# Expert stage of a graph network with a mixture of experts: table entries in registers, eight tiles per load

**Trace summary.** The page is one execution under the profiler, slowest core; times in us unless marked ns, Lnnn a source line. Parts: engine busy times, 40 slices in busy tenths (PEclk is TensorE's granted clock), DMA queues, the critical chain, the costliest instruction groups (busy, mean ns, idle before and its releaser), DMA issues.

```text
span 1315.8 us, 27900 instructions
## 1 busy us (share of the span) xinstructions
PE 1185.3 (90%) x7797; PEld 824.0 (63%) x7797; DVE 732.0 (56%) x1502; ACT 372.1 (28%) x725; POOL 200.9 (15%) x244
## 2 busy tenths in 40 slices
PE   5798999999999999999999999988999359889880
PEld 3686776665666666666666666655666248777770
DVE  7888999973444344432543444325555756555555
ACT  2675656550000000001221111111111224444443
POOL 2000000000121111111000000001111224555540
PEclk8998999999999999999999999989999559999995
DMA  6110011014433344323330333112433111222257
GB/s 159 42 51 24 25 37 31 30 41 117 102 91 86 71 99 100 88 57 90 128 122 28 107 104 103 40 30 82 118 113 116 36 33 58 74 78 74 78 151 207
DMA packets 76316, 105.99 MB, mean 81 GB/s; under 512 B 12929, under 2 KB 61880, under 8 KB 76108
## 3 DMA queue, kind: packets, MB, share of 16 engines
q1 hardware_dynamic: 62500, 72.44, 18.5%
q0 software_dynamic: 11376, 25.55, 8.4%
q10 hardware_dynamic: 2356, 6.93, 2.1%
HBM read 76.99 MB, written 37.49 MB: 87 GB/s over the span
## 4 chain that ended last, share of the span: by engine, by line
PE 68%; DVE 11%; issue 10%; DMA 4%; POOL 2%; DVEq 2%; ACT 1%; another core or an unknown queue 1%; ACTq 0%; SPq 0%; POOLq 0%
PE ps L1718 41%; PE ps L1696 7%; PE ps L1850 5%; PE ps L1834 5%; PE ps L1664 4%; DVE v_b L1086 3%; PE ps L1764 2%; PE ps L1632 1%; POOL v_a L737 1%; DMA h_ring<-h_dram 1%; DMA v_b<-xs_dram,v_a 1%; PE ps L1820 1%; DMA y_dram<-adj,v_a 1%; DMA adj<-y_dram 1%; PE ps L1804 1%
## 5 line engine op out<-in xcount | busy, mean ns | idle before, releaser
L1718 PE MATMUL ps<-v_a,adj 125*125 125x512 f16 x1375 | 297.3, 379 | 0.0
L1718 PE MATMUL ps<-v_b,adj 125*125 125x512 f16 x1250 | 270.2, 379 | 2.0 <-DVE v_b L1111 2.0
L1718 PEld LDWEIGHTS ps<-v_a,adj 125*125 (+1 forms) x1375 | 187.6, 136 | 109.0
L1718 PEld LDWEIGHTS ps<-v_b,adj 125*125 x1250 | 170.6, 136 | 101.4 <-issue 2.5
L1093 DVE SCALAR_TENSOR_TENSOR t_hi<-ps,cinv,t_hi 125x256 f32<-125x256 f32 x125 | 60.4, 483 | 236.1 <-ACT t_hi L848 236.1
L848 ACT ACTIVATE t_hi<-ps,cinv 125x256 f32<-125x256 f32 x125 | 59.2, 474 | 455.4 <-PE ps L1718 396.7
L1086 DVE TENSOR_TENSOR v_b<-v_b 125x2560 f16<-125x2560 f16 x125 | 180.3, 1487 | 7.1 <-PE ps L1664 6.5
L1764 PE MATMUL ps<-v_b,adj 125*125 125x512 f16 x625 | 143.4, 389 | 4.9 <-DVEq L1279 3.0
L823 ACT ACTIVATE adj<-ps 125x625 f32 (+1 forms) x125 | 112.2, 906 | 66.8 <-PE ps L1664 65.9
L1834 PE MATMUL ps<-v_b,adj 128*128 128x128 f16 x1344 | 117.2, 223 | 8.6 <-issue 7.1
L1696 PE MATMUL ps<-v_a,adj 125*125 125x512 f16 x500 | 123.4, 380 | 0.0
(11 more groups left out here) (254 smaller groups left out, 953.6 us busy)
## 6 DMA issues: line engine op xcount, KB each, us to landing
h_ring<-h_dram SPq DMA_DIRECT2D x125, 125.0 KB
v_a<-L_ffn_W SPq DMA_DIRECT2D x32, 256.0 KB, 3.6
v_b<-L_ffn_W SPq DMA_DIRECT2D x32, 256.0 KB, 3.4
adj<-w_dram SPq DMA_DIRECT2D x16, 512.0 KB, 4.9
w_dram<-w_hi SPq DMA_DIRECT2D x32, 128.0 KB, 1.9
hx_dram<-h_dram POOLq DMA_DIRECT2D x25, 125.0 KB, 2.5
hx_dram<-x POOLq DMA_DIRECT2D x25, 125.0 KB, 3.3
hx_dram<-L_gnn_b_out POOLq DMA_DIRECT2D x25, 125.0 KB, 4.1
```

The lines of the kernel that those rows point to most:

```text
L1718: last = te.matmul(ps[0:NP, u, :], of_tile(adj[0:NP, 0:ADJ], i, u, a * NP, NP), source[:, a, :], start=(a == 0), stop=(a == T - 1))
```

**Starting point.**

| what | value |
| --- | --- |
| median of three runs | 1317.78 us (1315.79 to 1319.9) |
| the profiled execution's own time | 1317.61 us |
| its span in the trace | 1315.8 us |
| expert stage, first L1834 matmul to last L1850 matmul begun | 1077.8 to 1283.7 us |
| TensorE busy in 1100 to 1260 us | about 18 us of every 20 |
| last 30 us, combining and storing | VectorE, ScalarE, DMA |

**Reference program.**

```python
xn = (x - mu) * rsqrt(var + EPS) * gamma + beta
top_vals, top_idx = top_k(xn @ Wr + br, 2)
w = softmax(top_vals)
for e in range(8):
    h = gelu(xn @ W1[e] + b1[e])             # 256 -> 512
    y = y + (h @ W2[e] + b2[e]) * w_full[:, e, None]   # 512 -> 256
x = x + y
```

**Change tried.** One load instruction call now names eight neighbouring entries of a table and returns eight register values, which serve eight tiles. `FU` is 8 and the number of tiles is 56, so each table is loaded seven times per engine instead of 56 times. On TensorE and VectorE the next load stands where the load for the next tile stood, but only in every eighth tile. On ScalarE it stands ahead of the last tile of a group, whose own entry is taken out before.

```diff
@@ def loaded(table, most):
             def load(j, eng):
                 _, values = nc.values_load_multi_w_load_instructions(
-                    table[0:1, j:j + 1], engines=[eng.engine], min_val=0, max_val=most,
+                    table[0:1, j:j + FU], engines=[eng.engine], min_val=0, max_val=most,
                     skip_runtime_bounds_check_because="a minimum with it made the table")
-                return values[0]
+                return values
             return load
@@ ScalarE, expert stage
-            e = experts(0, act)
+            of_group = experts(0, act)
             for j in range(FT):
-                e_next = experts(j + 1, act) if j + 1 < FT else None
+                e = of_group[j % FU]
+                if (j + 1) % FU == 0 and j + 1 < FT:
+                    of_group = experts(j + 1, act)
                 tile(j, e)
-                e = e_next
@@ def ffn_tiles(eng, count, unroll, lag, tables, steps, transposed, hidden, result):
-    entries = {0: [load(0, eng) for load in tables]}
+    entries = {}
+
+    def load_group(j):
+        for k, entry in enumerate(zip(*(load(j, eng) for load in tables))):
+            entries[j + k] = entry
+    load_group(0)
     transposed(0)
     transposed(1)
     for j in range(count + lag):
...
             if j < count:
                 hidden(j, b, *entries[j])
-            if b == 0 and j + 1 < count:
-                entries[j + 1] = [load(j + 1, eng) for load in tables]
+            if b == 0 and (j + 1) % unroll == 0 and j + 1 < count:
+                load_group(j + 1)
         entries.pop(j - lag, None)
```

**Effect.** The kernel needs nearly the same time, 0.26% more.

The kernel after takes 1320.01 us in the median against 1316.09 us before (42 runs of each). The ratio is 1.0026, with a 95% interval of 1.0019 to 1.0033: by the ratio the change makes the kernel 3.4 us slower (the two medians lie 3.9 us apart). The profiled execution of the kernel after took 1319.25 us, with a span of 1317.3 us, that of the kernel before 1317.61 us, so these two traces lie only 1.6 us apart.

The account below looks back on a forecast made before the run. TensorE was taken to bound the expert stage. Of 7.6 us of small holes there, removing 49 of 56 loads would return 6.6 us, cut to 4.5 us; the forecast was 1313.3 us, range 1309.0 to 1319.0 us.

Parts of the forecast that it names:

- The step that failed: Expert stage: TensorE bounds it, busy 18.08 of 20 us, so what ScalarE and VectorE save should be worth almost nothing.
- the small holes on TensorE: Second layer, L1850: weight loads wait on "issue" nearly once a tile; matmuls lose 7.0 us in 190 us, 7.6 in the stage.
- a load of eight entries may last longer than one of one: Register loads on TensorE: one of the reasons for taking 4.5 us instead of 6.6 us as the gain.
- 4.5 us in the sum: Gain left from 6.6 us of TensorE holes, after irregular holes, longer loads and new waits for gather or gelu.
- the irregular holes in the first layer: TensorE at L1834: fewer holes, up to 1.2 us, no table loaded; looked like instructions running dry, left as they are.
- The way to a loss that the prediction named: TensorE: one call costs eight loads, stalling some 2 us every eighth tile, giving 1320 us; slower by over 0.3% had 0.11.

**Why the prediction was wrong.**

The prediction was 1313.3 us, with a range of 1309.0 to 1319.0 us. Measured were 1320.01 us, a ratio of 1.0026 (1.0019 to 1.0033) to the kernel before.

**The main cause** is VectorE's part of the change: its two loads of one entry in every tile became two loads of eight entries in every eighth tile. With the whole change made except that VectorE again loads both tables in every tile, the kernel takes 1312.57 us, a ratio of 0.9979 (0.9967 to 0.9992). VectorE's part alone thus costs 0.47%, some 6 us. The same test on ScalarE gives 1.0027, so its loads don't matter.

**The step that failed** is the sentence that what the change takes from ScalarE and VectorE should be worth almost nothing, since VectorE is busy only 11 of 20 us. It weighed VectorE's busy time and not what its pace does to the others. Each of VectorE's results releases a scatter on GpSimd, and a gather follows it 1.3 us later. Where two scatters began at most 3.0 us apart, which I call bunched, TensorE then stalled in steps of 0.75 us, with no semaphore between its matmuls. There were 12 such pairs in the trace after against 7 before, all followed by stalls. The stalls (idle times of more than 0.45 us before a weight load, between 1085 and 1275 us, other than waits for gathers) rose from 11.8 to 28.1 us, and with VectorE's loads put back they are 14.6 us.

**Which half of VectorE's part does it** isn't separated. One half is that the short loads are gone: they kept a result at least 0.95 us from the start of the operation before it, and it is 0.67 us without them. The other is the two eight-entry loads, 2 x 0.61 us in one place. They hold up the result of every eighth tile, by about 1 us in five of six cases, and the next scatter follows close behind. All six pairs at these tiles are bunched after the change and one of them before; at the other tiles it is 6 before and 6 after. The stalls right behind these six pairs rose from 1.8 to 7.9 us, so the long loads have a visible share, though the stalls elsewhere rose from 10.1 to 20.2 us too. A run with the short loads left out and no long ones, or with the long ones spread over the group, would have told.

**Whether the spacing matters** was tested by setting it directly. With the full change and a useless operation of 0.58 us on GpSimd after each scatter, no two scatters were closer than 3.0 us between 1090 and 1262 us, the stalls fell from 28.1 to 8.7 us and the ratio to the kernel before was 0.9984 (0.9970 to 0.9999) against 1.0026. With an operation of 0.93 us it was 5.8 us of stalls and 0.9983 (0.9969 to 0.9997). VectorE's long loads were in place both times, so what they cost comes through what follows them. Idle time moved to waits for gathers (4.8 us after the change, 14.6 and 20.0 us here), so not all of the drop in stalls need be due to the spacing: a TensorE that waits elsewhere also demands fewer instructions.

**What was right** is the reading of the small holes on TensorE as register loads. The idle times of at most 0.45 us before its weight loads fell from 15.4 to 2.8 us. The prediction also allowed that a load of eight entries may last longer than one of one: it took 0.602 us against 0.302 us.

**What was mis-sized** is what that is worth: 4.5 us in the sum. With the change on TensorE alone the kernel took 1314.33 us (0.9993, 0.9980 to 1.0005), within the noise of no gain. Between the two kernels that group on VectorE and ScalarE, TensorE's part moves the ratio from 1.0037 to 1.0026, 1.4 us, and the intervals overlap. The time freed in the small holes is mostly spent again: with the change on TensorE alone they fell from 15.4 to 3.6 us, but stalls rose from 11.8 to 15.0 us and waits for gathers from 3.7 to 8.7 us. Why they rose isn't shown. The other way round, a second load a tile on TensorE, 17.0 us in sum, cost only 5 us (1.0076 against 1.0037), and stalls fell from 20.4 to 7.2 us.

The same slip stands in the step on the irregular holes in the first layer, "where no table is loaded; they look like the stream of instructions running dry, and I leave them as they are". Idle times of this kind, long and with "issue" as the releaser, were the part of the profile that the change moved most. The way to a loss that the prediction named was a load that costs eight times as much and stalls TensorE 2 us at every eighth tile. The time it gave, 1320 us, is the measured one, but by luck: the load on TensorE cost twice as much, and grouping there costs nothing. The loads in one place that may cost something are VectorE's.

**Placement of the code** was a rival that wasn't tried by itself. TensorE's own instructions are the same in the full change and in the kernel with VectorE put back, and their stalls are 28.1 and 14.6 us, so a change in TensorE's program isn't needed. Where the instructions lie in memory wasn't controlled in any run.

**What stays open** is how a bunch of scatters and gathers reaches TensorE. It isn't the bytes of the gathers: with half of them the stalls were 28.3 us and the time 1318.39 us (1.0029). The number of rows, GpSimd's issuing itself and the scatters' bytes weren't separated. Nor is 3.0 us a limit by itself: pairs 3.0 to 3.3 us apart were followed by a stall in 5 of 5 cases after the change, and in 7 of 27 with the operation of 0.58 us added. The length of TensorE's stream may have a part. With the weights' block as a constant TensorE has about 82 instead of 104 instructions a tile, and only 10 of 21 bunched pairs were followed by a stall, but there it also waited 16.5 us for gathers. If that stream arrived at no more than about 29 instructions per us, which was my first theory, the kernel would have been some 30 us faster than the kernel after; it was 9 us (1309.37 us, 0.9956).

**What to carry to other kernels.**

Before changing the waits of an engine that isn't the bottleneck, look at what it releases. Several short waits gathered into a long one can hold up one release and bring the next close behind it. Where the busiest engine shows idle steps put down to "issue" and no semaphore in between, line them up with the starts of the gathers and scatters: here a stall followed 86 of 100 pairs of scatters at most 3.0 us apart, and 26 of 338 pairs more than 3.3 us apart, over eleven traces. A change to several engines is best taken engine by engine: on TensorE and ScalarE this one gained (0.9979), and with VectorE added it lost (1.0026).

**What the runs showed of the hardware.**

A register load from SBUF takes 0.302 us on TensorE for one entry and 0.602 us for eight, that is 43 ns for each further entry. The Trainium skill, page "Runtime: NRT & Kernel Launch", section "Instruction fetch mechanics", gives loads that fill registers about 200 ns a register even in bulk. That would make eight entries 1.6 us, an estimate from the page. The trace has 0.602 us for a table in SBUF, and the measurement decides. The section "Terms" of that page of the Trainium skill has such loads come from HBM, so the figure may hold for those; no run here loads registers from HBM.

The Trainium skill says in the same page's section "Instruction fetch mechanics" that the fetching of instructions is hidden, since the sequencer is slower than what fills its memory. No run here shows what the steps of 0.75 us are, so it can't be told whether they contradict it.

In the kernel after TensorE stalls in the middle of matmuls without a semaphore between them, in 21 groups of steps that last 0.5 to 2.6 us, with 28.1 us idle in 190 us. Most of them come right behind two close scatters of GpSimd; that one causes the other isn't shown. Work added to GpSimd, 56 x 0.58 us, made the kernel after 0.4% faster (ratio 0.9984 against 1.0026).
